# Down products of pairs 12 to 19 turned to features on partitions and split in f32r parts; the routing weighed out of PSUM by VectorE

### Which function is being tuned?

```python
def _L0_attn_ref(x, norm_w, norm_b, qkv_w, qkv_b, proj_w, proj_b):
    h = (x - mu) / jnp.sqrt(var + LN_EPS) * norm_w + norm_b
    q, k, v = split(h @ qkv_w.T + qkv_b)
    w = jax.nn.softmax(jnp.einsum('ncq,nck->nqk', q, k * scale), axis=2)
    return jnp.einsum('nqk,nck->ncq', w, v) @ proj_w.T + proj_b + x
def _L0_ffn_ref(hidden_states, router_w, gate_w, up_w, down_w):   # 16 experts, 352 features, top 8
    topk_vals, topk_idx = jax.lax.top_k(x @ router_w.T, TOP_K)
    dense_w = zeros.at[rows, topk_idx].add(softmax(topk_vals))
    h = silu(einsum('th,efh->etf', x, gate_w)) * einsum('th,efh->etf', x, up_w)
    return einsum('te,eth->th', dense_w, einsum('etf,ehf->eth', h, down_w))
xn = _layernorm(x)                      # x is 4 x 512 x 128
x = x + _L0_attn_ref(xn, ...) * _silu(_L0_ffn_ref(xn, ...))
```

### What does the change do?

Pairs 12 to 15 join pairs 16 to 21 in having their downs summed in PSUM with features on partitions, with 256 tokens in one product. For pairs 12 to 19 h and the down weights are split in high and low f32r parts (high by ScalarE, low by GpSimd) and three f32r products are made for each block; pairs 20 and 21 stay f32. The routing weight is multiplied into silu(gate), which ScalarE now writes back to PSUM, by VectorE, and GpSimd's multiplication is gone. The routing weights are transposed behind pair 6 and not 10, and copied to the strips two a pair from pair 8. The low part of pair 3's weights goes from VectorE to GpSimd, the additional weight splits from pairs 10, 12, 14 to 7, 9, 11. The first gate product waits for the high parts alone, the router has four products for six, and its small tiles lie in PSUM. The accumulated halves end together.

```diff
-DVE_LO = (1, 3)
-EXTRA = (10, 12, 14)
+DVE_LO = (1,)
+EXTRA = (7, 9, 11)
+
+ROWS, WHOLE = 12, 20
+PART_RING, WD_RING = 4, 5
 WARM_UP, WARM_MID, WARM_END = 10, 0, 2
 
-OTHER, BIAS, DENSE_T, Z, GRAM, KEYS, SCORES, MIX, FOLD, Z_T, OUT = 7, 9, 10, 10, 11, 12, 13, 17, 18, 19, 20
+OTHER, DENSE_T, BIAS, Z, GRAM, KEYS, SCORES, MIX, FOLD, Z_T, OUT = 7, 6, 9, 10, 11, 12, 13, 17, 18, 19, 20
...
-        own = [n - OWN_LAG] if 0 <= n - OWN_LAG < E else []
-        return own + ([n - CROSS_LAG] if n - CROSS_LAG >= E else [])
+        tokens = [n - OWN_LAG] if 0 <= n - OWN_LAG < ROWS else []
+        return tokens + ([n - CROSS_LAG] if n - CROSS_LAG >= ROWS else [])
...
+        def patterns(n):
+            a, b = (n - ROWS,) * 2 if n < E else (E - ROWS + g for g in cross_groups(n))
             if a == b:
-                return route[:, a:a + 1, cols].broadcast_to([P, 2, cols.stop - cols.start])
-            return route[:, a:b + 1, cols]
-
-
-        def weigh_cuts(n):
-            return [half(k) for k in range(CH)] if n == PAIRS - 1 else [slice(0, T)]
-
-        def weighed(m, k):
-            return m - E + 1 + (k if m == PAIRS - 1 else 0)
+                return route[:, a:a + 1, :].broadcast_to([P, 2, T])
+            return route[:, a:b + 1, :]
+
+        def routes_of(n):
+            return (n - ROWS if n < E else E - ROWS + max(cross_groups(n))) + 1
+
+
+        def strip_row(r):
+            return CROSS + r if r < E - ROWS else r - (E - ROWS)
+
+        def in_parts(m):
+            return ROWS <= m < WHOLE
...
             def split(dst, n, k):
                 w = n % W_RING
                 for b in range(2):
-                    last = product(dst[:, b * T:(b + 1) * T], w_hi[:, w, k, b, :], w_lo[:, w, k, b, :], x2)
+                    out, hi, lo = dst[:, b * T:(b + 1) * T], w_hi[:, w, k, b, :], w_lo[:, w, k, b, :]
+                    nc.tensor.matmul(out, hi, x2[:, 0, :], start=True, stop=False)
+                    if n == 0 and k == 0 and b == 0:
+                        pe.wait_ge(s_xlo, CH)
+                    nc.tensor.matmul(out, hi, x2[:, 1, :], start=False, stop=False)
+                    if k == 0 and b == 0:
+                        wait_lo(pe, n, 1)
+                    last = nc.tensor.matmul(out, lo, x2[:, 0, :], start=False, stop=True)
                 return last
             def gate(n):
                 if n >= GATE_RING:
-                    pe.wait_ge(s_silu, n - GATE_RING + 1)
+                    if n - GATE_RING < ROWS:
+                        pe.wait_ge(s_silu, n - GATE_RING + 1)
+                    else:
+                        pe.wait_ge(s_weigh, n - GATE_RING - ROWS + 1)
                 if n == 0:
-                    pe.wait_ge(s_xlo, CH)
-                wait_lo(pe, n, 1)
+                    pe.wait_ge(s_xhi, CH)
+                pe.wait_ge(s_whi, hi_count(n) - len(pieces(n)) + 1)
                 split(gate_ps[n % GATE_RING], n, 0).then_inc(s_gate, 1)
...
             def turn_acc():
-                pe.wait_ge(s_acc, CH * E)
+                pe.wait_ge(s_acc, CH * ROWS)
                 for k in range(CH):
-                    nc.tensor.matmul(ffn_ps[k], acc[:, k, :], ident[:, :], start=True, stop=False)
-
-
-            def down_cross(m, k, stop=False):
-                pe.wait_ge(s_weigh, weighed(m, k))
+                    nc.tensor.matmul(ffn_ps[:, half(k)], acc[:, k, :], ident[:, :], start=False, stop=False)
+
+
+            def down_rows(m):
+                if in_parts(m):
+                    pe.wait_ge(s_hlo, m - ROWS + 1)
+                    pe.wait_ge(s_wdlo, m - ROWS + 1)
+                else:
+                    pe.wait_ge(s_hid, m + 1)
                 for b in range(2):
-                    last = nc.tensor.matmul(ffn_ps[k], stage[:, m, 2, b, :],
-                                            h[:, m % H_RING, b * T + k * P:b * T + (k + 1) * P],
-                                            start=False, stop=(stop and b == 1))
-                return last
+                    tokens = slice(b * T, (b + 1) * T)
+                    if in_parts(m):
+                        wd, hh, hl = wd_hi[:, m % WD_RING, b, :], h_hi[:, m % PART_RING, tokens], h_lo[:, m % PART_RING, tokens]
+                        nc.tensor.matmul(ffn_ps, wd, hh, start=(m == ROWS and b == 0), stop=False)
+                        nc.tensor.matmul(ffn_ps, wd, hl, start=False, stop=False)
+                        last = nc.tensor.matmul(ffn_ps, wd_lo[:, m % WD_RING, b, :], hh, start=False, stop=False)
+                    else:
+                        last = nc.tensor.matmul(ffn_ps, stage[:, m, 2, b, :], h[:, m % H_RING, tokens], start=False, stop=(m == PAIRS - 1 and b == 1))
+                last.then_inc(s_rows, 1)
...
             def router():
                 pe.wait_ge(s_rt, 1)
                 for j in range(CH):
-                    last = product(misc[:, j * E:(j + 1) * E], x2[:, 0, half(j)], x2[:, 1, half(j)], rt2)
+                    parts = misc[:, 2 * j * E:2 * (j + 1) * E]
+                    nc.tensor.matmul(parts, x2[:, 0, half(j)], rt2.rearrange("p s e -> p (s e)"), start=True, stop=False)
+                    last = nc.tensor.matmul(parts[:, 0:E], x2[:, 1, half(j)], rt2[:, 0, :], start=False, stop=True)
                 last.then_inc(s_logit, 1)
...
-                if n == E + CROSS_LAG:
-                    turn_acc()
                 for m in downs_after(n):
-                    if m < E:
+                    if m < ROWS:
                         down_own(m)
                     else:
-                        for k in range(CH):
-                            down_cross(m, k)
+                        down_rows(m)
+                if n == ROWS + CROSS_LAG:
+                    turn_acc()
                 if n == DENSE_T:
                     dense_transpose()
...
-            for k in range(CH):
-                for m in LATE:
-                    last = down_cross(m, k, stop=(m == PAIRS - 1))
-                last.then_inc(s_ffn[k], 1)
+            for m in LATE:
+                down_rows(m)
...
+                g = gate_ps[n % GATE_RING]
+                nc.scalar.activation(s_buf[:, n % S_RING, :] if n < ROWS else g, g, ACT.Silu).then_inc(s_silu, 1)
+
+            def split_down_hi(m):
+                act.wait_ge(s_wload[m], 16)
+                if m - WD_RING >= ROWS:
+                    act.wait_ge(s_rows, m - WD_RING - ROWS + 1)
+                nc.scalar.copy(wd_hi[:, m % WD_RING, :, :], stage[:, m, 2, :, :]).then_inc(s_wdhi, 1)
+
+            def split_h_hi(m):
+                act.wait_ge(s_hid, m + 1)
+                if m - PART_RING >= ROWS:
+                    act.wait_ge(s_rows, m - PART_RING - ROWS + 1)
+                nc.scalar.copy(h_hi[:, m % PART_RING, :], h[:, m % H_RING, :]).then_inc(s_hhi, 1)
...
+                if in_parts(n - 1):
+                    split_h_hi(n - 1)
+                    split_down_hi(n - 1)
...
+            act.wait_ge(s_rows, PAIRS - ROWS)
             for k in range(CH):
-                act.wait_ge(s_ffn[k], 1)
-                nc.scalar.activation(yT[:, half(k)], ffn_ps[k], ACT.Silu).then_inc(s_y, 1)
+                nc.scalar.activation(yT[:, half(k)], ffn_ps[:, half(k)], ACT.Silu).then_inc(s_y, 1)
...
+            def split_down_lo(m):
+                pool.wait_ge(s_wdhi, m - ROWS + 1)
+                if m - WD_RING >= ROWS:
+                    pool.wait_ge(s_rows, m - WD_RING - ROWS + 1)
+                nc.gpsimd.tensor_tensor(wd_lo[:, m % WD_RING, :, :], stage[:, m, 2, :, :],
+                                        wd_hi[:, m % WD_RING, :, :].bitcast(F32), ALU.subtract).then_inc(s_wdlo, 1)
+
+            def split_h_lo(m):
+                pool.wait_ge(s_hhi, m - ROWS + 1)
+                if m - PART_RING >= ROWS:
+                    pool.wait_ge(s_rows, m - PART_RING - ROWS + 1)
+                nc.gpsimd.tensor_tensor(h_lo[:, m % PART_RING, :], h[:, m % H_RING, :],
+                                        h_hi[:, m % PART_RING, :].bitcast(F32), ALU.subtract).then_inc(s_hlo, 1)
...
-                if n >= E:
-                    weigh(n)
+                if in_parts(n - 1):
+                    split_h_lo(n - 1)
+                    split_down_lo(n - 1)
...
+            def weigh(n):
+                dve.wait_ge(s_silu, n + 1)
+                dve.wait_ge(s_route, routes_of(n))
+                s, g = (buf.rearrange("p (b t) -> p b t", b=2) for buf in (s_buf[:, n % S_RING, :], gate_ps[n % GATE_RING]))
+                nc.vector.tensor_tensor(s, g, patterns(n), ALU.mult).then_inc(s_weigh, 1)
+
             def hidden(n):
                 dve.wait_ge(s_up, n + 1)
-                dve.wait_ge(s_silu, n + 1)
-                if n >= H_RING:
+                if n < ROWS:
+                    dve.wait_ge(s_silu, n + 1)
+                else:
+                    dve.wait_ge(s_weigh, n - ROWS + 1)
+                if n - H_RING >= ROWS:
+                    dve.wait_ge(s_rows, n - H_RING - ROWS + 1)
```

(116 more changed lines are left out.)

### What did one profiled run look like?

How to read it: one execution, slowest core, us unless ns; L and a number is a source line. 1 busy time by engine, 2 the same in 40 slices (tenths; PEclk the granted TensorE clock), 3 DMA queues, 4 the chain that set the end, 5 groups by cost and what they waited for, 6 DMA issues and landing times.

```text
span 68.3 us, 1457 instructions; the slowest of 8 cores (67.5 to 68.3 us)
## 1 busy us (share of the span) xinstructions
PE 63.1 (92%) x508; PEld 61.3 (90%) x508; DVE 43.0 (63%) x122; ACT 29.8 (44%) x61; POOL 38.8 (57%) x45
## 2 busy tenths in 40 slices
PE   3995999899999999999999999999999999999920
PEld 3994999799999999999989988999998999999910
DVE  1146899996644659668996666786999544340330
ACT  0706466692463276326834823475333335030110
POOL 5144361599535087989960998179406789808000
PEclk9999999999999999999999999999999999999999
DMA  0858999999988999999982000000000000000011
GB/s 0 170 113 229 259 332 292 288 349 298 158 101 253 290 333 353 328 337 355 345 315 102 5 0 0 0 0 0 10 0 0 5 0 10 0 0 0 0 38 38
DMA packets 5015, 9.74 MB, mean 143 GB/s; under 512 B 656, under 2 KB 2192, under 8 KB 5008
## 3 DMA queue, kind: packets, MB, share of 16 engines
q1 hardware_dynamic: 4720, 9.57, 47.2%
q10 hardware_dynamic: 288, 0.07, 0.5%
HBM read 9.51 MB, written 0.13 MB: 141 GB/s over the span
## 4 chain that ended last, share of the span: by engine, by line
PE 76%; DMA 8%; DVE 8%; issue 2%; SPq 2%; ACT 1%
PE psum L271 20%; PE psum L238 15%; PE psum L239 13%; PE psum L240 13%; PE psum L286 8%; DMA stage<-w_all 8%; DVE w_lo L185 2%; PE psum L334 2%; DVE lr L581 2%; PE psum L352 1%; PE psum L280 1%; PE psum L361 1%; PE psum L311 1%; SPq L216 1%; SPq L217 1%
## 5 line engine op out<-in xcount | busy, mean ns | idle before, releaser
L185 POOL TENSOR_TENSOR w_lo<-stage,w_hi 128x512 fp32r<-128x512 f32 (+1 forms) x21 | 26.0, 1253 | 14.6 <-ACT w_hi L415 14.5
L238 PE MATMUL psum<-x,w_hi 128*128 128x256 f32 x88 | 26.8, 304 | 0.6 <-POOL w_lo L185 0.4
L240 PE MATMUL psum<-x,w_lo 128*128 128x256 f32 x88 | 24.8, 282 | 0.0
L239 PE MATMUL psum<-x,w_hi 128*128 128x256 f32 x88 | 24.8, 282 | 0.0
L545 DVE TENSOR_TENSOR h<-s_buf,psum 128x512 f32<-128x512 f32 x22 | 15.0, 686 | 11.1 <-PE psum L240 9.9
L421 ACT ACTIVATE s_buf<-psum 128x512 f32<-128x512 f32 x22 | 13.1, 596 | 19.5 <-PE psum L240 19.5
L238 PEld LDWEIGHTS psum<-x,w_hi 128*128 128x128 f32 x88 | 16.7, 190 | 1.3 <-DVE x L615 0.5
L271 PE MATMUL psum<-stage,h 128*128 128x128 f32 x128 | 16.9, 275 | 0.0
L239 PEld LDWEIGHTS psum<-x,w_hi 128*128 128x128 f32 x88 | 16.8, 191 | 0.0
L240 PEld LDWEIGHTS psum<-x,w_lo 128*128 128x128 f32 x88 | 16.7, 190 | 0.0
L415 ACT CAST w_hi<-stage 128x512 fp32r<-128x512 f32 (+1 forms) x24 | 13.5, 581 | 6.9 <-DMA stage<-w_all 6.9
(11 more groups left out here) (106 smaller groups left out, 42.9 us busy)
## 6 DMA issues: line engine op xcount, KB each, us to landing
stage<-w_all SPq DMA_DIRECT2D x20, 384.0 KB, 14.9
stage<-w_all SPq DMA_DIRECT2D x2, 256.0 KB, 5.5
col_sb<-columns SPq DMA_DIRECT2D x1, 322.0 KB, 10.2
stage<-w_all SPq DMA_DIRECT2D x2, 128.0 KB, 4.2
x_sb<-x SPq DMA_DIRECT2D x1, 128.0 KB, 10.3
bqk_bc<-bias_row SPq DMA_DIRECT2D x1, 128.0 KB, 12.8
xT_sb<-xT SPq DMA_DIRECT2D x1, 128.0 KB, 14.5
outT<-yT SPq DMA_DIRECT2D x2, 64.0 KB, 1.6
```

The source lines that it names most:

```text
L185: eng.tensor_tensor(cut(w_lo, c % W_RING, piece), cut(stage, c, piece), cut(w_hi, c % W_RING, piece).bitcast(F32), ALU.subtract).then_inc( ...
L238: nc.tensor.matmul(dst, hi, pair[:, 0, :], start=True, stop=False)
L239: nc.tensor.matmul(dst, hi, pair[:, 1, :], start=False, stop=False)
L240: return nc.tensor.matmul(dst, lo, pair[:, 0, :], start=False, stop=True)
```

### What were the times without the change?

| | before |
|---|---|
| median of 3 runs | 70.24 us |
| the profiled execution, its own time | 70.04 us |
| its span (slowest core; cores 67.5 to 68.3) | 68.3 us |
| TensorE products busy | 63.1 us (92%) |
| VectorE busy | 43.0 us (63%) |
| GpSimd busy | 38.8 us (57%) |
| ScalarE busy | 29.8 us (44%) |
| granted TensorE clock | 0.996 to 1.00 on every core |
| downs of pairs 0 to 15 (L271), share of the chain | 20% |
| downs of pairs 16 to 21 (L286), share of the chain | 8% |

### What was expected?

TensorE was taken to bound the kernel, busy nearly without a break from 7 to 65 us. 70.24 - 2.2 + 0.6 + 1.4 gave 70.0 us, stated as 69.9, range 69.0 to 71.0.

### What happened to the run time?

Change in run time: +4.7%.

The changed kernel takes 73.35 us (median of 5 runs, 73.01 to 73.86) against 70.26 us of the kernel before, run beside it. The ratio is 1.047, with a 95% interval from 1.043 to 1.051. It is 3.1 us slower.

The account below looks back on a forecast made before the run.

Parts of the forecast that it names:

- 1.4 us of waits: TensorE's added waits: 1.2 us at the mix and 0.2 us at the Gram product.
- 2.2 us of gains: Time off TensorE's path: 1.4 us from products of pairs 12 to 19 and 0.8 us at the start.
- The wait at the mix: At pair 17 TensorE comes about 0.8 us sooner while the softmax's sum comes later: a wait of 1.2 us.
- VectorE's weighing: VectorE multiplies in the routing weight during the attention's softmax, at 0.68 us a pair, like the hidden product.
- case for the other side: GpSimd holds VectorE in the softmax; waits at Gram and mix sum to 2.6 us, ending at 71.2; slower: 0.27.
- The wait at the Gram product: The Gram product waits 0.2 us behind two more route copies.
- The start: GpSimd making pair 3's low part, low parts waited for only at the third product, fewer router products: 0.8 us less.
- Cheaper products: Downs of pairs 12 to 19 as six f32r products, about 0.71 for 0.89 us a pair: 1.4 us less.
- GpSimd holding VectorE: VectorE operations between SBUF tiles in the softmax are held while GpSimd works, which is now throughout.
- The end: After the last SiLU VectorE does four steps of 0.3 us in a row instead of two: plus 0.6 us.

### Why was the prediction wrong?

The forecast was 69.9 us, in a range of 69.0 to 71.0; measured were 73.35 us. It was wrong in direction: it set 1.4 us of waits and 0.6 us at the end against 2.2 us of gains, and on the slowest core the waits (2.15 us at the mix, 0.83 us at the Gram product) and the low clock behind the first (1.5 us) came to 4.5 us.

The main cause is the wait of TensorE at the attention's mix, behind pair 17, and the lower clock that follows it. TensorE issues nothing for 2.15 us there (50.55 to 52.70), and then, on the slowest core, works for 3.3 us at a granted clock of 0.51. With the mix and what follows it hung one pair later and nothing else changed, the wait was gone and the stretch from the Gram product to the end of VectorE's last step fell from 33.42 to 30.72 us, exactly the length of before; the whole kernel went from 1.047 to 1.016 of the one before in the executions whose clock stayed up. Three of its five executions still had one or two cores at a mean clock of 0.976, without a wait at the mix, and what brought it down there is not shown.

Point by point:

- **The wait at the mix, put at 1.2 us: mis-sized, 2.0 us of idle time (2.15 us without an issue).** The mechanism was right: TensorE comes sooner and the softmax's sum later. The step that failed is how much sooner, put at 0.8 us from the end of pair 15's ups. From there it is 0.9 us (4.8 us to the mix for 5.7), but the softmax runs from the scores' product on, which stands ahead of pair 14. From that product TensorE, with no downs behind pairs 14 and 15, is at the mix after 8.46 us, where before it took 10.3 us: 1.8 us sooner. The softmax's sum, made by VectorE and ScalarE, took 9.80 us from that product and takes 10.12, only 0.3 us more. So TensorE's lead became the wait, and with it went the 0.4 us that pairs 12 and 13 gave of the forecast's 1.4 us of cheaper products (an estimate: twice 0.89 less 0.71 us).
- **VectorE's weighing, put at 0.68 us a pair: right.** It takes 0.69 us.
- **The clock: the step that was missing.** The forecast priced a wait at its own length, also in its case for the other side (2.6 us of waits, 71.2 us). Filling the wait with nine products whose results are thrown away, which left the mix as late as it was, kept the mean clock at 0.994 or above on all cores in the profiled execution and brought the ratio from 1.047 to 1.028, 1.3 us; between two cores of one execution, one with the drop and one without, it is 1.5 us. In the profiled execution two cores of eight show the drop, and in each of the five executions the slowest core is one with a mean clock of 0.972 to 0.976; since the slowest core is the time, one such core is enough. The Trainium skill ("TensorE: Matmul & The Clock Gate", section "What's actually happening") says that the throttled clock is the default and that activity releases it; the runs agree in kind, with 0.51 behind a wait of 2.15 us on two cores and 1.00 on every core behind the same stretch filled, though six cores kept 1.00 behind the same wait.
- **The wait at the Gram product, put at 0.2 us: mis-sized, up to 1.1 us (0.83 us on the slowest core), and its cause was wrong.** Named were two route copies ahead of z on VectorE. With z put ahead of them nothing was gained (from the Gram product to the end 33.43 for 33.42 us, ratio 1.043), since z ended with GpSimd's second weight split in both orders. By the traces z's scale, rr, leaves GpSimd about 1.1 us later (it starts at 32.35 for 31.27 us at the median of the cores), behind a weight split of 1.25 us that the change brought forward; no run tests this by itself. On core 0 z ends 1.5 us later and TensorE comes 0.3 us sooner, and the Gram product starts 0.76 us later than before. On the slowest cores z ends 0.2 us later and TensorE's earlier arrival makes the rest of the wait. With the mix one pair later this wait was 2.09 us on the slowest core.
- **The start, put at 0.8 us: mis-sized, 0.5 us.** On core 0 pair 1's downs come at 14.12 for 14.65 us. The wait at the Gram product used it up: the Gram product starts at 35.75 us on the slowest core, and at 35.55 before.
- **Cheaper products, 1.4 us: right in size, wrong in what they bring.** Six f32r products take 0.12 us each, as forecast. But ScalarE and GpSimd pay for their operands: h and down weights are split in the same stretch as the softmax runs. With the same downs left in f32, 0.86 us a pair, the sum came 1.1 us sooner after the scores, the wait at the mix was 0.6 us, the clock did not drop, and the kernel was at 1.018 of the one before. The f32r parts for all eight pairs, meant to save, thus cost 2.9% with the mix where it is.
- **GpSimd holding VectorE: right, but the sum came only 0.3 us later in all.** A step of the softmax that took 1.12 us before takes 0.57 us now, while a later one grew from 0.28 to 0.83 us. Such a VectorE step with both inputs in SBUF thus took 0.83 us with GpSimd at work and 0.28 with GpSimd at rest (also with the downs left in f32), while the reduction behind it took 0.28 us with the f32r parts and without. The Trainium skill ("SBUF — State Buffer", section "Who interferes with whom") has an instruction of VectorE with two SBUF inputs contend with a GpSimd instruction that reads SBUF, and has a reduction never do so; the trace agrees on both with these numbers.
- **The end, put at 0.6 us: right.** From TensorE's last product to VectorE's last step it is 1.57 us, and was 0.95.

With the mix later 1.6% remained. Two waits of TensorE are seen there that the kernel before does not have: 0.7 us for GpSimd's last down weights, and 2.09 us at the Gram product on the slowest core. With the mix later and f32 downs for pairs 18 and 19, the first was gone, the second was 1.24 us, and the kernel stood level with the one before (0.998, interval 0.995 to 1.002). How much of the difference each piece makes is open, since part of it lay ahead of the Gram product, in code that is the same in both.

### What carries over to other kernels?

Before moving work of the bottleneck engine behind a point where it meets another engine's chain, measure the slack at that point: here it was nil (the mix ran right behind a down product, half a microsecond after the softmax's sum), so every microsecond saved ahead of it became a wait. When the meeting point can be moved, move it with the work: one pair later gave back 2.7 us of the stretch behind the Gram product. Look at the helpers in the same way: a weight split brought forward on GpSimd stood ahead of z's scale, and the Gram product waited. Price a hole in TensorE's stream of some 2 us at more than its length, as the products behind it may run at half the clock on some of the cores, and the slowest core sets the time.

### What did the runs show of the hardware?

- A hole of 2.15 us in a TensorE stream that had been dense since the Gram product was followed, about 1 us after its end, by 3.3 us at 1.2 GHz on two cores of eight, and by nothing on the other six, which had the same hole. In another execution, of the kernel with z ahead of the route copies, four of the eight cores showed it behind the same hole, and none behind holes of up to 2.1 us at the Gram product.
- VectorE's z steps, from SBUF to SBUF, ended about 0.1 us behind the end of a GpSimd split: two z tiles took 2.49 or 2.02 us, depending on where in GpSimd's splits of 1.24 us they began, and ended with the second split both times.
- The same VectorE product of two SBUF tiles of 128x128 took 0.83 us beside GpSimd's splits and 0.28 us with GpSimd at rest, and a reduction of one tile 0.28 us in both.
